# State space stage: small quantities with tokens on the partitions, and the gate by SiLU

## What was changed

Rows and angles are projected with the tokens on the partitions (4 tiles of 128 tokens, 44 columns each); the bias goes in by a product with one row. The sums over tokens are products with a triangular matrix, and with ones for the tiles before; the shift by one token is a product too. Sine and cosine are taken with each angle read four times, and transposed to the layout of B and C. The cumulated decays are transposed to rows. GpSimd's work on rows goes to VectorE, the gate is one SiLU per half in the table set that has the sine, and the matmuls without use are left out of this phase's own code (those of the norm at its end stay). The swap matrix carries the sine's sign. The order of diagonals and pairs on VectorE changes. The diff is cut to the new lines and to those that the prediction speaks of; what they replace stands in the listing above.

```diff
-                nc.gpsimd.tensor_tensor(w1[:], mix[:], dt[:], ALU.mult).then_inc(pool_step, 1)
...
-                nc.gpsimd.tensor_scalar(ez[:], ez[:], 1e18, 1.0, ALU.min, ALU.add).then_inc(z_clamped, 1)
...
+                nc.gpsimd.memset(ncs[:], 0.0).then_inc(set_up, 1)
...
+                pool.wait_ge(cc_ready, 1)
+                nc.gpsimd.tensor_tensor(by_head(xc), by_head(xt[:]), per_head(cc[:]), ALU.mult).then_inc(xc_ready, 1)
...
+                def project_x(j):
+                    last = nc.tensor.matmul(x_ps[j // 2][:, DI * (j % 2):DI * (j % 2) + DI], xs[:, P * j:P * j + P], ss.w_x, start=True, stop=True)
+                    if j % 2:
+                        last.then_inc(x_ready, 1)
+                def spread_over_states(to, of):
                     for j in range(NT):
+                        last = nc.tensor.transpose(to[:, P * j:P * j + P], of[:, j].rearrange("p q a -> p (q a)"), c.ident)
+                    last.then_inc(spread, 1)
                 def n_row(h):
...
-                def keep_warm(n, to=ang_ps[:, 0:H]):
...
+                    nc.tensor.matmul(n_ps[h % 2], ss.pick[:, P * h:P * h + P], ncs[:], start=True, stop=True).then_inc(n_ready, 1)
...
+                nc.tensor.matmul(rows_ps, ss.so_far[0:1], ss.row_bias[0:1].unsqueeze(1).to_broadcast([1, NT, ROWS + NA]), start=True, stop=False)
...
+                    last = nc.tensor.matmul(rows_ps[:, j], xs[:, P * j:P * j + P], ss.w_rows, start=False, stop=(j == NT - 1))
+                last.then_inc(rows, 1)
                 pe.wait_ge(bc_copied, 1)
                 nc.tensor.matmul(cent_ps, ss.centre64, bc[:], start=True, stop=True).then_inc(centred, 1)
...
-                keep_warm(2)
...
+                project_x(0)
+                project_x(1)
+                pe.wait_ge(set_up, 2)
+                pe.wait_ge(stepped, 1)
+                nc.tensor.matmul(sum_ps, ss.so_far, summed_in, start=True, stop=False)
+                for j in range(NT - 1):
+                    last = nc.tensor.matmul(sum_ps[:, j + 1:], one[:], summed_in[:, j:j + 1].to_broadcast([P, NT - 1 - j, NH + NA]),
+                                            start=False, stop=(j == NT - 2))
+                last.then_inc(summed, 1)
...
                 nc.tensor.matmul(var_ps, ss.ones64, sq[:], start=True, stop=True).then_inc(var_ready, 1)
+                project_x(2)
+                project_x(3)
+                for f in range(2):
+                    nc.tensor.matmul(z_ps[f], ss.w_z[:, f], xs[:], start=True, stop=True).then_inc(z_ready, 1)
+                pe.wait_ge(w2_ready, 1)
+                pe.wait_ge(decayed, 1)
+                nc.tensor.matmul(shift_ps, ss.next_one, shifted_in, start=True, stop=False)
+                nc.tensor.matmul(shift_ps[:, 0:NT - 1], ss.last[0:1], shifted_in[0:1, 1:], start=False, stop=True).then_inc(shift_ready, 1)
+                pe.wait_ge(n_copied, 1)
...
+                for j in range(NT):
+                    last = nc.tensor.transpose(turned_ps[:, P * j:P * j + P], n_cols[:, j], c.ident)
+                last.then_inc(n_turned, 1)
+                pe.wait_ge(sines, 1)
+                pe.wait_ge(reduced, 2)
+                pe.wait_ge(cc_ready, 1)
+                spread_over_states(sin_ps, sin)
+                pe.wait_ge(v_ready, 1)
+                nc.tensor.matmul(swap_ps, ss.swap, v[:], start=True, stop=True).then_inc(swapped, 1)
+                pe.wait_ge(sines, 2)
+                spread_over_states(cos_ps, cos)
+                pe.wait_ge(n_rows, 1)
                 n_row(0)
                 n_row(1)
...
-                keep_warm(5)
...
-                keep_warm(5)
...
-                keep_warm(4)
...
-                keep_warm(2)
...
-                keep_warm(3)
                 pe.wait_ge(rotated, 1)
...
+                    last = nc.tensor.matmul(own_ps[:, j:j + 1], prod[:, P * j:P * j + P], one[0:DS, 0:1], start=True, stop=True)
...
+                n_row(2)
                 n_row(3)
...
-                keep_warm(1, z_ps[0][:, 0:H])
...
+                act.wait_ge(bc_ready, 1)
+                nc.scalar.activation(bc[:], bc_ps, ACT.Copy).then_inc(bc_copied, 1)
...
+                nc.scalar.activation(row_log[:], rows_ps[:, :, 0:ROWS], ACT.Abs).then_inc(row_abs, 1)
...
+                act.wait_ge(centred, 1)
+                nc.scalar.activation(sq[:], cent_ps, ACT.Square).then_inc(squared, 1)
...
+                act.wait_ge(stepped, 1)
+                nc.scalar.activation(decay, adt, ACT.Exp, scale=-1.0).then_inc(decayed, 1)
+                act.wait_ge(var_ready, 1)
+                nc.scalar.activation(rstd[:], var_ps, ACT.Ln, bias=c.eps[:]).then_inc(var_log, 1)
+                act.wait_ge(var_log, 1)
+                nc.scalar.activation(rstd[:], rstd[:], ACT.Exp, scale=-0.5).then_inc(rstd_ready, 1)
+                nc.scalar.preload_act_table_set(SILU)
...
+                act.wait_ge(reduced, 1)
+                nc.scalar.activation(sin[:], r[:].unsqueeze(2).to_broadcast([P, NT, COPIES, NA]), ACT.Sin).then_inc(sines, 1)
+                act.wait_ge(reduced, 2)
+                nc.scalar.activation(cos[:], rc[:].unsqueeze(2).to_broadcast([P, NT, COPIES, NA]), ACT.Sin).then_inc(sines, 1)
+                act.wait_ge(set_up, 2)
+                act.wait_ge(n_turned, 1)
+                nc.scalar.activation(ncs[0:NH], turned_ps, ACT.Copy).then_inc(n_rows, 1)
+                act.wait_ge(swapped, 1)
+                nc.scalar.activation(v_swapped[:], swap_ps, ACT.Copy).then_inc(swap_copied, 1)
...
-                    nc.scalar.activation(ez[:, f], z_ps[f], ACT.Exp, scale=-1.0).then_inc(z_exp, 1)
...
+                    nc.scalar.activation(zs[:, f], z_ps[f], ACT.Silu).then_inc(zs_ready, 1)
...
-                nc.scalar.activation(ez[:], ez[:], ACT.Ln).then_inc(z_log, 1)
...
-                nc.scalar.activation(ez[:], ez[:], ACT.Exp, scale=-1.0).then_inc(z_sig, 1)
...
+                for h in range(NH):
+                    decays(h)
...
-                phased = mark(nc.vector.tensor_tensor_scan(phase[:], one[:], step[:], 0.0, ALU.mult, ALU.add))
...
+                nc.vector.scalar_tensor_tensor(out=soft[:], in0=rows_ps[:, :, 0:2 * NH], scalar=0.0, in1=row_log[:, :, 0:2 * NH],
+                                               op0=ALU.max, op1=ALU.add).then_inc(soft_ready, 1)
+                dve.wait_ge(soft_ready, 1)
+                added = mark(nc.vector.tensor_reduce(dt_sum[:], dt, AX_X, ALU.add))
+                nc.vector.scalar_tensor_tensor(out=adt, in0=sp_a, scalar=1e-4, in1=dt, op0=ALU.max, op1=ALU.mult)
+                dve.wait_ge(dve_step, added)
+                nc.vector.scalar_tensor_tensor(out=step, in0=rows_ps[:, :, ROWS:], scalar=1.0 / NH, in1=dt_sum[:].unsqueeze(2).to_broadcast([P, NT, NA]),
+                                               op0=ALU.mult, op1=ALU.mult).then_inc(stepped, 1)
+                nc.vector.scalar_tensor_tensor(out=mix[:], in0=rows_ps[:, :, 2 * NH:ROWS], scalar=0.0, in1=row_log[:, :, 2 * NH:ROWS],
...
-                nc.vector.tensor_tensor_scan(ncs[:, 0:T], one[0:NH], adt[:], 0.0, ALU.mult, ALU.add).then_inc(ncs_ready, 1)
+                dve.wait_ge(summed, 1)
+                nc.vector.tensor_copy(n_cols[:], sum_ps[:, :, 0:NH]).then_inc(n_copied, 1)
+                phase = sum_ps[:, :, NH:]
+                turns = mark(nc.vector.tensor_scalar(k[:], phase, 0.5 / np.pi, ROUND, ALU.mult, ALU.add))
...
+                taken = mark(nc.vector.scalar_tensor_tensor(out=less[:], in0=k[:], scalar=-TWO_PI_HI, in1=phase, op0=ALU.mult, op1=ALU.add))
...
+                dve.wait_ge(mixed, 1)
+                weighed = mark(nc.vector.tensor_tensor(w1[:], mix[:], dt, ALU.mult))
+                dve.wait_ge(dve_step, weighed)
+                nc.vector.tensor_tensor(w2, dt, w1[:], ALU.subtract).then_inc(w2_ready, 1)
...
                 normed = mark(nc.vector.tensor_tensor(v[:], cent_ps, rstd[:], ALU.mult))
...
+                dve.wait_ge(shift_ready, 1)
+                dve.wait_ge(n_copied, 1)
+                nc.vector.tensor_tensor(cols[:], n_cols[:], shift_ps[:, :, 2 * NH:ROWS], ALU.add).then_inc(cols_ready, 1)
+                went = mark(nc.vector.tensor_tensor(carried[:], w1[:], shift_ps[:, :, 0:NH], ALU.mult))
+                dve.wait_ge(dve_step, went)
+                nc.vector.tensor_tensor(cc[:], carried[:], shift_ps[:, :, NH:2 * NH], ALU.add).then_inc(cc_ready, 1)
...
+                dve.wait_ge(swap_copied, 1)
+                dve.wait_ge(spread, 1)
+                nc.vector.tensor_tensor(t2[:], v_swapped[:], sin_ps, ALU.mult)
+                dve.wait_ge(spread, 2)
+                turned = mark(nc.vector.tensor_tensor(t1[:], v[:], cos_ps, ALU.mult))
...
                 nc.vector.tensor_tensor(crot[:], t1[DS:P], t2[DS:P], ALU.add).then_inc(rotated, 1)
...
+                dve.wait_ge(cols_ready, 1)
+                diagonals(0)
                 dve.wait_ge(rotated, 1)
...
+                diagonals(1)
                 pairs(0)
...
```

(133 more changed lines are left out.)

84 lines of the change are left out of this document (1 added, 83 removed).

## The computation

```python
z, x, Bp, Cp, dd_dt, dd_A, trap_raw, angles = jnp.split(u @ W_in, idx, axis=-1)
Bp = _layernorm(Bp, Bn_g, Bn_b)
Cp = _layernorm(Cp, Cn_g, Cn_b)
DT = jax.nn.softplus(dd_dt + dt_bias)                     # 4 heads per token
phase = jnp.cumsum(angles * DT.mean(axis=-1, keepdims=True), axis=1)   # 32 angles per token
Bp_rot, Cp_rot = _rope_pairs(Bp, phase), _rope_pairs(Cp, phase)
decay = jnp.exp(jnp.minimum(-jax.nn.softplus(dd_A), -1e-4) * DT)
trap = jax.nn.sigmoid(trap_raw)
Bx = jnp.einsum('blhp,bln->blhpn', x4, Bp_rot)
inp = (trap * Bx + (1 - trap) * Bx_prev) * DT             # one token back
# h = decay * h + inp;  y = h . C, over the tokens
y = (y + D_param * x4) * jax.nn.silu(z4)
out = y.reshape(B_, L, D_INNER) @ W_out
```

## The kernel as it stood

| | before |
|---|---|
| median of 3 runs | 388.8 us (388.63 to 390.03) |
| profiled execution | 389.48 us |
| its span, slowest core (core 1) | 387.7 us |
| state space phase on that core | 214.4 to 263.2 us |
| engines busy in these 48.8 us | PE 43.18, DVE 35.53, ACT 22.81, POOL 15.22 us |
| granted TensorE clock in them | 0.97 |
| engines busy over the span | PE 91%, DVE 66%, ACT 56%, POOL 38% |

### One profiled run, no edit

One profiled execution on the slowest core, in us unless ns is written; L12 is line 12 of the kernel. 1 busy time (PEld: TensorE's weight loads), 2 busy tenths in 40 slices (PEclk: granted clock), 3 DMA queues, 4 the chain that ended last, 5 costly groups with the idle time before them and its releaser, 6 DMA issues. The chain is left out here.

```text
span 387.7 us, 5973 instructions; the slowest of 8 cores (384.7 to 387.7 us)
## 1 busy us (share of the span) xinstructions
PE 354.2 (91%) x2140; PEld 176.1 (45%) x2140; DVE 257.6 (66%) x479; ACT 217.0 (56%) x471; POOL 147.8 (38%) x150
## 2 busy tenths in 40 slices
PE   5988879999999998999999889697999998999995
PEld 4553322332332324534445466463356763356762
DVE  0599877895585424769875699817768536858632
ACT  2741334464646864788974366422598353588353
POOL 4075443463100000058881193103855302855410
PEclk9999999999999999999999999989999999999999
DMA  6595980000000002980000000000130000120000
GB/s 168 148 228 108 343 244 3 0 3 0 0 2 0 3 0 61 308 319 3 0 1 3 1 0 0 2 0 2 28 70 3 2 0 0 25 65 9 4 0 27
DMA packets 8406, 21.14 MB, mean 55 GB/s; under 512 B 1420, under 2 KB 5004, under 8 KB 7596
## 3 DMA queue, kind: packets, MB, share of 16 engines
q1 hardware_dynamic: 8232, 20.62, 19.1%
q10 hardware_dynamic: 144, 0.13, 0.1%
HBM read 16.69 MB, written 2.88 MB: 50 GB/s over the span
## 5 line engine op out<-in xcount | busy, mean ns | idle before, releaser
L792 ACT ACTIVATE probs<-psum 128x512 f32<-128x512 f32 x64 | 37.6, 596 | 39.7 <-PE psum L612 34.8
L882 DVE TENSOR_REDUCE row_max<-psum 128x1 f32<-128x512 f32 x64 | 40.9, 683 | 11.8 <-PE psum L592 11.5
L1037 POOL TENSOR_TENSOR hidden_parts<-hidden_gated,hidden_parts 128x512 f16<-128x512 f32 x26 | 32.2, 1260 | 23.7 <-ACT hidden_parts L1114 23.6
L2091 ACT ACTIVATE l_probs<-psum,l_negmax,l_rq 128x128 f32<-128x128 f32 x64 | 28.4, 456 | 5.5 <-DVE l_negmax L2172 5.5
L503 POOL TENSOR_TENSOR rot<-turned_halves 128x512 f32<-128x512 f32 x16 | 20.4, 1296 | 16.6 <-DVE turned_halves L876 16.6
L1197 DVE TENSOR_TENSOR hidden_gated<-hidden,psum 128x512 f32<-128x512 f32 x32 | 21.2, 683 | 6.1 <-PE psum L1056 4.8
L509 POOL TENSOR_TENSOR rot_lo<-rot,rot_hi 128x512 f16<-128x512 f32 x16 | 18.3, 1156 | 18.2 <-ACT rot_hi L785 18.2
L1796 POOL TENSOR_TENSOR l_probs<-l_probs,l_prob_inverse 128x256 f32<-128x256 f32 x32 | 18.9, 612 | 16.6 <-DVE l_prob_inverse L2177 16.6
L610 PE MATMUL psum<-rot_hi,angle_hi 128*128 128x512 f16 x64 | 24.6, 385 | 0.0
L611 PE MATMUL psum<-rot_lo,angle_hi 128*128 128x512 f16 x64 | 24.3, 379 | 0.0
L612 PE MATMUL psum<-rot_hi,angle_lo 128*128 128x512 f16 x64 | 24.3, 379 | 0.0
(11 more groups left out here) (348 smaller groups left out, 877.0 us busy)
## 6 DMA issues: line engine op xcount, KB each, us to landing
l_weights<-in_l_weights SPq DMA_DIRECT2D x2, 2075.5 KB, 18.4
keys<-in_keys SPq DMA_DIRECT2D x1, 2048.0 KB, 12.8
values<-in_values SPq DMA_DIRECT2D x1, 2048.0 KB, 19.6
values<-values SPq DMA_DIRECT2D x14, 128.0 KB, 2.3
l_consts<-in_l_consts SPq DMA_DIRECT2D x1, 1104.0 KB, 9.8
ss_weights<-in_ss_weights SPq DMA_DIRECT2D x1, 812.0 KB, 6.1
q_slots<-values SPq DMA_DIRECT2D x6, 128.0 KB, 4.5
k_slots<-values SPq DMA_DIRECT2D x6, 128.0 KB, 4.7
```

Source lines behind the costliest of these rows:

```text
L792: nc.scalar.activation(probs[(4 * t + j) % 3][:, 2 * pair + rr], score_banks(t, j, pair)[rr], ACT.Exp, scale=SCALE).then_inc(exped, 1)
L882: nc.vector.tensor_reduce(row_max[:, k, pair, rr:rr + 1], rough_banks(u, k)[rr], AX_X, ALU.max).then_inc(maxed, 1)
L1037: nc.gpsimd.tensor_tensor(hg_parts[x % (BEHIND + 1)][:, 1], hg[x % BEHIND][:], hg_parts[x % (BEHIND + 1)][:, 0], ALU.subtract).then_inc(po ...
L2091: last = nc.scalar.activation(probs[u % 2][:, slot], score[u % 2][n][:, P * e:P * e + P], ACT.Exp, bias=negmax[u % 2][:, slot:slot + 1], s ...
```

## Forecast, written ahead of the run

VectorE was taken to bound the kernel where the change acts. Rotation 6 us earlier, plus 1.3 for the SiLU, minus 1 for hand-overs, gave 6.3 us less: 382.3 us predicted, range 379.5 to 387.0.

## Measured

Run time went down by 1.6%.

The changed kernel takes 383.44 us (median of 4 runs, 382.63 to 383.6), the kernel before 389.19 us beside it (4 runs). The ratio is 0.9837, 95% interval 0.9811 to 0.9862: about 1.6% faster (the two medians alone give 0.985). The profiled execution took 383.6 us, its slowest core (core 3) 381.8 us. Comparisons here leave disturbed runs out: two of the four with the SiLU alone, and one of the four with fillers put back.

A forecast was written before the change was run, and what follows sets the result against it.

The forecast's parts named there:

- The total, 6.3 us less and 382.3 us: Whole kernel: 6 us from the earlier rotation plus 1.3 from the gate minus 1 for hand-overs; 0.83 chance of faster.
- Removing the wide angles and GpSimd's rows frees about 10 us of VectorE: VectorE before the rotation: narrower angles, and products for the two scans, were claimed to remove some 10 us.
- the relay that replaces them ends the rotation 6 us earlier: Added chain through ScalarE and TensorE, followed from 214.4 us: rotation's end at about 232 instead of 237.9 us.
- the spread of sine: One step of the added chain before the rotation, taken at 1.2 us.
- The eight reduction steps: Angles on VectorE, 128 columns wide with tokens on partitions: estimated 0.25 us each, about 2.2 us together.
- the products in place of the scans: The two scans before the rotation become products, like the small-tile group of 8 that takes 1.16 us.
- Width as the reason: Angles on VectorE: 128 columns wide with tokens on partitions, eight steps at 0.25 us, against reductions of up to 1.64 us.
- GpSimd's row chain goes too, so the normalisation's two operations run alone: VectorE ahead of the rotation: the normalisation no longer has GpSimd's row work beside it; no separate size given.
- The SiLU is worth 1.3 us: Behind the rotation: the SiLU takes the gate's two products off VectorE, 1.3 us more gained.
- The clock will rather give 1 us back at the second pair of heads, counted as a quarter: Second pair of heads, mean granted clock 0.72: closer following of the first may return 1 us, a quarter counted.
- The slow scenario of the prediction: Without fillers the clock falls earlier, about 10 us of matmuls take nearly twice as long: 391 us; slower, chance 0.07.
- One microsecond for hand-overs: Unseen hand-overs and more small semaphored steps may cost 1 us, subtracted from the gain.

## Afterwards

### Why the prediction was right, and where it missed

The kernel went from 389.19 to 383.44 us. The main cause of the gain: the rotation of B and C, which everything behind it waits for, ends 7.8 us earlier (23.50 to 15.69 us after the start of the state space phase, on cores with the full clock up to there). The phase as a whole became 8.6 us shorter on the best cores, 47.13 to 38.52 us.

The 7.8 us divide as follows, by changes made one after the other in the old kernel. The SiLU in place of the gate's Exp, clamp, Ln and Exp gave 1.17. Two limits that hid each other gave 3.37 when both went. One is VectorE, slowed by GpSimd's row operations beside it: cutting those rows to 8 columns took VectorE's 512-wide reductions from 1.64 to 0.69 us and from 1.28 to 0.42 us. The other is the queue of 14 unused matmuls ahead of the swap product. Removing the first alone gave 0.26 us, and the second alone -0.46 us (there the swap ran at half clock, 2.05 us against 1.02). The last 3.27 us belong to the new layout as a whole.

In the kernel's time this division shows only in part, because the slowest core pays for the clock. The SiLU alone took the time to 0.989 of the old kernel's (0.9845 to 0.9936), some 4.3 us less. With both limits gone as well it was 0.9898: the phase fell to 41.4 us on four cores, but the slowest took 47.05, at a granted clock of 0.65 behind the rotation. The whole change has 0.9837.

- *The total, 6.3 us less and 382.3 us.* Measured 383.44 us, 5.75 us less by the medians beside each other. The direction was right, but the total came out near by luck: the gains were priced too small, and the clock and a later start of the phase, for which the sum had no cost, took the difference back. In the profiled executions the slowest core's phase fell by 7.3 us (48.78 to 41.46) and began 1.45 us later, which leaves 5.9.
- *Removing the wide angles and GpSimd's rows frees about 10 us of VectorE, and the relay that replaces them ends the rotation 6 us earlier.* Direction right, size too small: VectorE's busy time ahead of the rotation's end went from 20.2 to 7.4 us, and the rotation came 7.8 us earlier where the clock holds, 6.3 us on cores that lost it at the start. The relay through ScalarE and TensorE does bind now (VectorE idle for 3.03 us ahead of the rotation), but the rotation ended at 15.7 us and not at the estimated 17.6. Part of it is the spread of sine, which was taken at 1.2 us and took 0.65, and that of cosine, 0.60. The eight reduction steps took 2.1 us together, as estimated (the forecast's 8 times 0.25 is 2.0, not 2.2), and the products in place of the scans 1.1.
- *Width as the reason.* Only a small part. With the changed kernel's reductions made 512 wide again, the rotation ended 1.23 us later and the phase became 0.88 us longer, while the ratio, 0.9824, was not apart from 0.9837. Of the 8.6 us the phase won, the SiLU alone gave 2.4, short rows and the missing fillers together 3.4 on top, and 2.9 are left for the new layout as a whole (width, sums by products instead of scans, another order of the work). How these 2.9 divide was not measured beyond the width.
- *GpSimd's row chain goes too, so the normalisation's two operations run alone.* The collision was right, but read at the wrong place and hardly priced. In the old kernel the row chain was over at 230.2 us and the normalisation began at 232.3, beside the clamp of the gate (3.67 us from 230.31). The clamp made one of its two operations take 1.23 instead of 0.55 us. The row chain slowed the angles' reductions; the forecast noted this ("up to 1.64 us each while GpSimd works beside them") but gave it no price of its own. The Trainium skill, page "SBUF — State Buffer", section "Who interferes with whom", says that a VectorE instruction with two SBUF inputs contends with a GpSimd instruction that reads SBUF, and that one in a two-port mode, which `tensor_scalar` can enter, contends with GpSimd too. The traces agree for the reductions: those two kinds went from 1.64 and 1.28 to 0.69 and 0.42 us, while the product that reads PSUM took 0.68 or 0.69 us in every case. Not every operation beside GpSimd was slowed: a scan (1.21 us from 223.00) and a `tensor_scalar` (0.39 us from 224.14) kept their times beside GpSimd's first row operation (2.28 us from 223.37). Whether GpSimd was the one that waited there was not tested; cut to 8 columns, that operation still took 1.16 us.
- *The SiLU is worth 1.3 us.* Mis-sized: with the SiLU alone in the old kernel the phase shortened by 2.38 us, since the clamp on GpSimd had slowed VectorE too (1.40 to 0.69 us for one reduction, 1.23 to 0.55 us for one step of the normalisation). On the slowest core it was 4.0 us, as the clock held on all eight cores.
- *The clock will rather give 1 us back at the second pair of heads, counted as a quarter.* This step failed. The second pair did get the full clock on the slowest core, but the clock fell earlier. At the first projections it was 0.83 over 4.03 us. Around the first pair it was 0.65 over 14.5 us, and two row products took 3.78 us instead of 1.88. The phase takes 38.5 us on three cores and 40.1 to 41.5 on five, so the clock costs at least 1.6 to 2.9 us on those, and the time is that of the slowest core. The slowest core of the old kernel had lost 1.65 us by the same measure, so the clock took 1.3 us more than before where the forecast had it give 0.25 back. Unused matmuls put back into the changed kernel's waits brought the ratio to 0.9793 (0.9757 to 0.983), not clearly apart from 0.9837. The slow scenario of the prediction named this mechanism, and it came, at a third or less of what it was priced (391 us in all).
- *One microsecond for hand-overs* can't be seen inside the relay, whose end came 1.9 us earlier than the estimate without it; 1.45 us was lost by a later start of the phase on the slowest core, which the change doesn't explain.

### What to carry to other kernels

When an operation takes twice what its shape takes elsewhere in the same trace, look at what GpSimd does beside it before making the operation smaller. Before a filler matmul is counted as free, ask what real product will queue behind it once the other engines become faster. Where two limits are about equally long, an experiment that removes one of them shows almost nothing (0.26 and -0.46 us here, against 3.37 for both). And on several cores compare the stage on each of them: the best core shows most nearly what a change won, the slowest what the clock took back. Here 3.4 us won in the phase of the best cores did not show in the time at all.

### What the runs showed of the hardware that was not expected

GpSimd operations on only 4 partitions slowed VectorE's operations on all 128 by a factor of 2.4 to 3 (0.69 to 1.64 us, 0.42 to 1.28 us), much as the clamp on 128 partitions did (0.69 to 1.40, 0.55 to 1.23). Fillers put back into the changed kernel, with which the clock stayed at 1.00 from the rotation to the heads on seven of eight cores did not keep it in the rest of the phase: it fell at the first projections on five of eight cores (0.59 over 3.2 us on one), where the old kernel, whose first products are four of 512 columns in a row, shows 1.00 over the first 3.2 us of all eight. Why it falls there was not tested.
